# Binary feed-forward stage: FP32 products replaced by three BF16 products against sign weights, weights loaded one stage earlier

## The diff under test

Each FP32 value of x and of hidden is split into three BF16 pieces: the first is the value cast to BF16 (ScalarE), the second is the cast of what is left (GpSimd), and the third is what is then left (VectorE makes both differences). Signs are held in BF16, and every product becomes three BF16 matmuls that accumulate in the same PSUM tile. Pieces of hidden have three buffers, hidden and the PSUM tile of the down product two. TensorE runs the up product two sequences ahead of the down product. The weights get their SBUF tiles before the cross-attention, whose SyncE queue loads them in its second half, one load every fourth group of heads. The layer norm of a sequence is spread over later rounds of VectorE. The declarations and the reworked sign functions are left out below.

```diff
@@ -2160,6 +2160,10 @@
                     fetch_rel(b + 1, quad - 2)
                 if n >= 1:
                     fetch_band(n - 1)
+                if n >= QUADS // 2 and n % 4 == 0 and (n - QUADS // 2) // 4 < len(prefetch):
+                    to, source = prefetch[(n - QUADS // 2) // 4]
+                    sp.dma_start(to, source).then_inc(prefetched, 16)
+            sp.wait_ge(prefetched, 16 * len(prefetch))
...
+def ffn_binary(nc, shared, name, weights, out):
...
+        w1, w2, w1_rows, w2_rows, bias1, bias2 = (
+            weights[n] for n in ("w1", "w2", "w1_rows", "w2_rows", "bias1", "bias2"))
+        sign1, sign2 = buf.sb("sign1", [P, EC, HID], BF16), buf.sb("sign2", [P, FC, E], BF16)
...
-        hidden = buf.sb("hidden", [P, FC, S])
+        x_rest = buf.sb("x_rest", [P, EC * S])
+        x_parts = buf.sb("x_parts", [P, 2, PARTS, EC * S], BF16)
+        hidden = buf.sb("hidden", [P, 2, FC, S])
+        rest = buf.sb("rest", [P, 2, HALF * S])
+        parts = buf.sb("parts", [P, KEEP, PARTS, FC, S], BF16)
         x_bias, z_raw = buf.sb("x_bias", [S, E]), buf.sb("z_raw", [S, E])
         norm = Norm(buf, shared)
-        ps_x, ps_y, ps_w = buf.psum("ps_x"), buf.psum("ps_y"), buf.psum("ps_w")
...
         @block.tensor
         def _(pe):
             def turn_x(b):
-                pe.wait_ge(xs_ready, b + 1)
-                wait(pe, xT_ready, b)
+                wait(pe, x_less, b)
                 for c in range(EC):
-                    last = nc.tensor.transpose(ps_x[:, c * S:(c + 1) * S], xs[:, c * P:(c + 1) * P], ident[:S, :S])
+                    last = nc.tensor.transpose(ps_x[:, c * S:(c + 1) * S], x[:, b, c * P:(c + 1) * P], ident[:S, :S])
                 last.then_inc(xT_raw, 1)
 
             def up(b):
-                pe.wait_ge(xT_ready, b + 1)
+                pe.wait_ge(x_third, b + 1)
+                pe.wait_ge(x_second, b + 1)
                 for m in range(FC):
                     if m % HALF == 0:
                         wait(pe, gelu_done, 2 * (b - 1) + m // HALF + 1)
                     for c in range(EC):
-                        last = nc.tensor.matmul(ps_h[m // HALF][:, m % HALF * S:(m % HALF + 1) * S],
-                                                w1[:, c, m * P:(m + 1) * P], xT[:, c, :],
-                                                start=(c == 0), stop=(c == EC - 1))
+                        for k in range(PARTS):
+                            last = nc.tensor.matmul(ps_h[m // HALF][:, m % HALF * S:(m % HALF + 1) * S],
+                                                    sign1[:, c, m * P:(m + 1) * P], x_parts[:, b % 2, k, c * S:(c + 1) * S],
+                                                    start=(c == 0 and k == 0), stop=(c == EC - 1 and k == PARTS - 1))
                     if m % HALF == HALF - 1:
                         last.then_inc(h_raw, 1)
 
             def down(b):
-                wait(pe, scaled, b)
+                wait(pe, scaled, b - 1)
                 for m in range(FC):
                     if m % HALF == 0:
-                        pe.wait_ge(gelu_done, 2 * b + m // HALF + 1)
-                    last = nc.tensor.matmul(ps_y[:S, 0:E], hidden[:, m, :], w2[:, m, :], start=(m == 0), stop=(m == FC - 1))
-                    if m % HALF == HALF - 1:
-                        last.then_inc(y_raw, 1)
+                        pe.wait_ge(third, 2 * b + m // HALF + 1)
+                    for k in range(PARTS):
+                        last = nc.tensor.matmul(ps_y[b % 2][:S, 0:E], parts[:, b % KEEP, k, m, :], sign2[:, m, :],
+                                                start=(m == 0 and k == 0), stop=(m == FC - 1 and k == PARTS - 1))
+                last.then_inc(y_raw, 1)
 
             turn_x(0)
+            turn_x(1)
             pe.wait_ge(signs_ready, 1)
             up(0)
-            turn_x(1)
+            turn_x(2)
+            up(1)
             pe.wait_ge(signs_ready, 2)
             pe.wait_ge(diag_ready, 1)
             pe.wait_ge(ones_ready, 1)
             nc.tensor.matmul(ps_w[:S, 0:E], ones[:, 0:S], alpha2_diag[:], start=True, stop=True).then_inc(row_raw, 1)
-
-            def body(b, next, after):
-                if next is not None:
-                    up(next)
-                if after is not None:
-                    turn_x(after)
+            for b in range(B):
+                if is_batch(b + 3):
+                    turn_x(b + 3)
+                if is_batch(b + 2):
+                    up(b + 2)
                 down(b)
...
         @block.scalar
         def _(act):
-            def take_xT(b):
+            def take_x(b):
                 act.wait_ge(xT_raw, b + 1)
-                wait(act, h_raw, 2 * b)
-                nc.scalar.copy(xT[:], ps_x[:, 0:EC * S].rearrange("p (c s) -> p c s", c=EC)).then_inc(xT_ready, 1)
...
-                    last = nc.scalar.activation(hidden[:, m, :], ps_h[m // HALF][:, m % HALF * S:(m % HALF + 1) * S],
+                if b >= 2:
+                    act.wait_ge(h_raw, 2 * (b - 1))
+                nc.scalar.copy(x_parts[:, b % 2, 0], ps_x[:, 0:EC * S]).then_inc(x_first, 1)
+
+            def gelu(b, i):
+                act.wait_ge(h_raw, 2 * b + i + 1)
+                if b >= 2:
+                    act.wait_ge(less, 2 * (b - 2) + i + 1)
+                for m in range(HALF * i, HALF * i + HALF):
+                    last = nc.scalar.activation(hidden[:, b % 2, m, :], ps_h[i][:, m % HALF * S:(m % HALF + 1) * S],
                                                 ACT.Gelu, bias=bias1[:, m:m + 1], scale=alpha1[:, m:m + 1])
-                    if m % HALF == HALF - 1:
-                        last.then_inc(gelu_done, 1)
-
-            take_xT(0)
+                last.then_inc(gelu_done, 1)
+                act.wait_ge(gelu_done, 2 * b + i + 1)
+                if b >= KEEP:
+                    act.wait_ge(y_raw, b - KEEP + 1)
+                half = slice(HALF * i, HALF * i + HALF)
+                nc.scalar.copy(flat(parts[:, b % KEEP, 0, half, :]), flat(hidden[:, b % 2, half, :])).then_inc(first, 1)
...
+            gelu(0, 0)
+            gelu(0, 1)
+            take_x(2)
+            gelu(1, 0)
+            gelu(1, 1)
             act.wait_ge(row_raw, 1)
             nc.scalar.copy(alpha2_row[:], ps_w[:S, 0:E]).then_inc(row_ready, 1)
+            for b in range(B):
+                if is_batch(b + 3):
+                    take_x(b + 3)
+                if is_batch(b + 2):
+                    gelu(b + 2, 0)
+                    gelu(b + 2, 1)
...
+            def rest_of_x(b):
+                dve.wait_ge(x_first, b + 1)
+                wait(dve, x_third, b)
+                wait(dve, x_second, b)
+                nc.vector.tensor_tensor(x_rest[:], ps_x[:, 0:EC * S], x_parts[:, b % 2, 0], ALU.subtract).then_inc(x_less, 1)
+
+            def third_of_x(b):
+                dve.wait_ge(x_second, b + 1)
+                nc.vector.tensor_tensor(x_parts[:, b % 2, 2], x_rest[:], x_parts[:, b % 2, 1], ALU.subtract).then_inc(
+                    x_third, 1)
+
+            def rest_of_hidden(b, i):
+                half = slice(HALF * i, HALF * i + HALF)
+                dve.wait_ge(first, 2 * b + i + 1)
+                wait(dve, third, 2 * (b - 1) + i + 1)
+                nc.vector.tensor_tensor(rest[:, i], flat(hidden[:, b % 2, half, :]), flat(parts[:, b % KEEP, 0, half, :]),
+                                        ALU.subtract).then_inc(less, 1)
+
+            def third_of_hidden(b, i):
+                half = slice(HALF * i, HALF * i + HALF)
+                dve.wait_ge(second, 2 * b + i + 1)
+                nc.vector.tensor_tensor(flat(parts[:, b % KEEP, 2, half, :]), rest[:, i],
+                                        flat(parts[:, b % KEEP, 1, half, :]), ALU.subtract).then_inc(third, 1)
+
+            def add_residual(b):
+                dve.wait_ge(y_raw, b + 1)
+                if b >= 1:
+                    dve.wait_ge(z_ready, b)
+                nc.vector.tensor_tensor(z_raw[:], ps_y[b % 2][:S, 0:E], alpha2_row[:], ALU.mult).then_inc(scaled, 1)
+                dve.wait_ge(scaled, b + 1)
+                dve.wait_ge(x_bias_ready, b + 1)
+                wait(dve, norm.x_ready, b)
+                nc.vector.tensor_tensor(norm.z[:], z_raw[:], x_bias[:], ALU.add).then_inc(z_ready, 1)
+                norm.take_stats(nc, dve, b, z_ready, b + 1, passed)
+
+            take_signs(0, w1, sign1)
+            rest_of_x(0)
             take_means(alpha1, w1_rows, E, alpha1_sum, alpha1_ready)
+            third_of_x(0)
+            rest_of_x(1)
+            take_signs(1, w2, sign2)
+            third_of_x(1)
             take_means(alpha2, w2_rows, HID, alpha2_sum, alpha2_ready)
...
             last.then_inc(diag_ready, 1)
+            for b in (0, 1):
+                rest_of_hidden(b, 0)
+                if b == 0:
+                    rest_of_x(2)
+                third_of_hidden(b, 0)
+                rest_of_hidden(b, 1)
+                third_of_hidden(b, 1)
```

(175 more changed lines are left out.)

3 lines of the change are left out of this document (removed).

## The computation

```python
def _L1_ffn_ref(x, w1, b1, w2, b2):
    def _binarize(w):
        alpha = jax.lax.stop_gradient(jnp.mean(jnp.abs(w), axis=1, keepdims=True))
        bw = alpha * jnp.sign(w)
        return w + jax.lax.stop_gradient(bw - w)
    h = jnp.einsum('bsd,hd->bsh', x, _binarize(w1)) + b1
    h = jax.nn.gelu(h, approximate=False)
    return jnp.einsum('bsh,dh->bsd', h, _binarize(w2)) + b2
...
x = _layernorm(x + _L1_xattn_ref(x, ctx_1024, ...), axis=-1)
x = _layernorm(x + _L1_ffn_ref(x, L1_ffn_w1, L1_ffn_b1, L1_ffn_w2, L1_ffn_b2), axis=-1)
```

## Where the time went without the edit

| what | value |
|---|---|
| median of 3 runs | 1926.92 us (1925.13 to 1930.23) |
| profiled execution, its own time | 1926.43 us |
| span of the profiled execution | 1924.6 us |
| granted TensorE clock over the span | 0.965 |
| busy over the span | PE 1699.2, PEld 1275.2, DVE 1310.4, ACT 1000.7, POOL 765.4 us |
| 1840 to 1880 us | PE 40.00, PEld 35.05, DVE 11.05, ACT 18.42, POOL 9.51 us |

### Profiler output for the unedited kernel

One profiled execution on the slowest core, in us unless ns is written; L12 is line 12 of the kernel. 1 busy time (PEld: TensorE's weight loads), 2 busy tenths in 40 slices (PEclk: granted clock), 3 DMA queues, 4 the chain that ended last, 5 costly groups with the idle time before them and its releaser, 6 DMA issues. The chain is left out here.

```text
span 1924.6 us, 48598 instructions
## 1 busy us (share of the span) xinstructions
PE 1699.2 (88%) x16548; PEld 1275.2 (66%) x16548; DVE 1310.4 (68%) x4860; ACT 1000.7 (52%) x3354; POOL 765.4 (40%) x1377
## 2 busy tenths in 40 slices
PE   2999999999868988985999799669999999998698
PEld 2666666666435655653999577547777777776687
DVE  1999999999344555554788577457777777777322
ACT  1666666666413443445333355367676767674343
POOL 1334444444311111110111465257777777775122
PEclk9999999999879999997999899879999999999899
DMA  8723424323324222210000000266666666662200
GB/s 216 248 105 110 136 95 148 106 89 127 128 66 133 69 68 71 68 36 2 2 1 2 1 2 2 59 140 174 166 170 170 171 169 168 169 171 67 95 18 18
DMA packets 215883, 190.20 MB, mean 99 GB/s; under 512 B 148452, under 2 KB 190260, under 8 KB 215636
## 3 DMA queue, kind: packets, MB, share of 16 engines
q1 hardware_dynamic: 192916, 136.08, 25.7%
q10 hardware_dynamic: 22720, 51.00, 9.2%
HBM read 94.42 MB, written 76.28 MB: 89 GB/s over the span
## 5 line engine op out<-in xcount | busy, mean ns | idle before, releaser
L2483 POOL TENSOR_SCALAR l1xa_probs<-l1xa_probs,l1xa_inverse,l1xa_gain 112x282 f32<-112x282 f32 (+2 forms) x768 | 347.3, 471 | 160.3 <-DVE l1xa_inverse L2410 160.3
L1588 DVE TENSOR_REDUCE l0xa_less_old<-l0xa_ps_r 112x2 f32<-112x750 f32 x128 | 114.3, 936 | 115.8 <-PE l0xa_ps_r L1408 115.6
L2337 ACT ACTIVATE l1xa_probs<-l1xa_ps_s,l1xa_neg_max 112x282 f32<-112x282 f32 (+1 forms) x512 | 191.7, 386 | 0.0
L1078 DVE MATCH_REPLACE8 l0sa_left<-l0sa_top,l0sa_left 128x112 f32<-128x112 f32 x672 | 167.0, 259 | 0.7 <-issue 0.5
L1134 POOL TENSOR_TENSOR l0sa_probs<-l0sa_kept,l0sa_exps 128x448 f32<-128x448 f32 x64 | 65.1, 1018 | 256.1 <-issue 188.0
L2417 DVE COPY l1xa_probsT<-l1xa_ps_r 128x448 f32<-128x448 f32 x256 | 143.3, 616 | 19.6 <-PE l1xa_ps_r L2222 17.1
L2337 ACT ACTIVATE l1xa_probs<-l1xa_text,l1xa_neg_max 112x77 f32<-112x77 f32 x256 | 93.3, 364 | 116.7 <-DVE l1xa_neg_max L2402 116.7
L2222 PE MATMUL l1xa_ps_r<-all_ident,l1xa_probs 112*96 112x112 f32 (+2 forms) x1024 | 134.3, 277 | 14.6 <-DVE l1xa_probsT L2417 7.1
L1076 DVE MAX8 l0sa_top<-l0sa_left 128x8 f32<-128x112 f32 x672 | 136.3, 262 | 0.3
L888 PE MATMUL l0sa_ps_r<-l0sa_audio,ctxp_w_k_audio 128*128 128x282 f32 x512 | 136.4, 405 | 0.2
L896 PE MATMUL l0sa_ps_r<-ctxp_w_v_audio,l0sa_audio 128*126 128x512 f32 (+1 forms) x288 | 135.7, 599 | 0.4
(11 more groups left out here) (270 smaller groups left out, 3995.9 us busy)
## 6 DMA issues: line engine op xcount, KB each, us to landing
scratch_k<-l0sa_keys SPq DMA_DIRECT2D x32, 750.0 KB, 4.1
l1xa_kT<-scratch_k ACTq DMA_DIRECT2D x64, 375.0 KB, 4.7
scratch_v_audio<-l0sa_values SPq DMA_DIRECT2D x32, 504.0 KB
scratch_rel<-l1xa_rel SPq DMA_DIRECT2D x32, 444.5 KB, 6.7
l1xa_v<-scratch_v_audio ACTq DMA_DIRECT2D x32, 384.0 KB
l1xa_skew<-scratch_rel SPq DMA_DIRECT2D x32, 269.5 KB, 3.4
scratch_spread<-l1xa_probs SPq DMA_DIRECT2D x64, 134.8 KB, 5.7
l0xa_context<-in_ctxT SPq DMA_DIRECT2D x16, 375.0 KB, 3.7
```

The lines of the kernel that those rows point to most:

```text
L1078: ins = nc.vector.match_replace(left[:, n % 2, i, :], top8[:, n % 2, i, r, :], source[:, i, :], TAKEN)
L1588: nc.vector.tensor_reduce(less_old[:, b % 2, first:first + NQ + 1:NQ], banks(("query", n, half))[:S, :, 0:CTX], AX_X, ALU.max, negate=True ...
L2337: last = nc.scalar.activation(probs[:, n % PROBS, h, to:end], sources[j], ACT.Exp, bias=neg_max[:, n % 2, j, h:h + 1], accum_out=total[:, ...
L2483: last = nc.gpsimd.tensor_scalar(at, at, inverse[:, n % 2, j, h:h + 1], gain[:, j:j + 1], ALU.mult, ALU.mult)
```

## Forecast, written ahead of the run

It took a VectorE-GpSimd loop to bound the last stage: start near 1806, first round 4, 13 x 7.0 = 91, tail 12 to 13 us, span ending near 1914 against 1924.6; time 1917 us, range 1905 to 1927 us.

## Measured

Run time went down by 0.53%.

| | before | after |
|---|---|---|
| median of 7 runs | 1926.92 us | 1919.37 us (1909.34 to 1922.44) |
| ratio of the times | | 0.9947, 95% interval 0.9929 to 0.9966 |
| profiled execution, its span | 1926.43, 1924.6 us | 1920.17, 1918.4 us |
| last norm of the cross-attention | 1781.27 us | 1786.72 us |
| from there to the end | 143.3 us | 131.7 us |

The time fell by about 0.5% by the ratio, which is not the quotient of the two medians (0.9961, within the same interval). The last stage lost 11.6 us, and the stages ahead of it gave 5.4 us back in the profiled execution.

The account below looks back on a forecast made before the run.

Parts of the forecast that it names:

- Pace passes to VectorE and GpSimd, 7.0 us a round: Last stage: a loop between VectorE and GpSimd sets the pace, 7.0 us a sequence, hardly under TensorE's old 7.42 us.
- TensorE at 5.5 to 6.4 us: Last stage: with three BF16 passes for each FP32 matmul, TensorE falls from 7.42 to about 5.5 to 6.4 us a sequence.
- Both layers: TensorE's matmuls per sequence: 48 of 112 columns take 3.0 us, 24 of 256 columns take 3.4 us or less.
- The terms of the round: One sequence through VectorE and GpSimd: split with norm, residual to bias add, casts, last subtraction and semaphores sum to 7.0 us.
- the split of x with a norm: Per sequence, VectorE makes the rest and third piece of x and applies a norm: about 1.3 us.
- from residual to bias add: Per sequence, residual, statistics, rstd and bias add take 3.4 us, with the 0.40 us copy gone.
- the two casts: GpSimd casts hidden only after the bias add, each an estimated 0.7 us at 448 columns, from 0.43 us at 256.
- the last subtraction with its waits: End of the round: VectorE's last subtraction of 448 columns adds 0.62 us, semaphores 0.2 us.
- Start and tail: Last stage: VectorE's loop starts near 1806, first round 4 us, serial tail of three norms 12 to 13 us, span ends near 1914.
- their landing of 11.0 us: Start of the last stage: the loads, moved earlier, lose their 11.0 us landing, though VectorE's signs, means and splits stay.
- The prefetch may cost the stage before 1 us: Cross-attention, the stage ahead of the last: loading the weights there may cost it 1 us.
- The path to slower, TensorE at half clock and 1965 us: Last stage: TensorE, partly idle, drops to half clock, 5.5 us become 11, time about 1965 us; chance of slower overall 0.10.

Follow-up runs that it names:

- prefetch alone: The FP32 kernel before with only the six weight loads moved into the cross-attention: 1915.04 us, ratio to before 0.9938; again, 1914.82 us, 0.9949.
- BF16 loop alone: The changed kernel with its loads put back at the start of the last stage: 1920.73 us, ratio to before 0.9944; again, 1916.64 us, 0.9951.
- order turned around: The changed kernel with VectorE's rests and GpSimd's casts of hidden put ahead of residual, norm and bias add: 1910.7 us, ratio to before 0.9889.
- two products of three: The changed kernel with the third piece's matmuls left out in both layers, all pieces still made: 1920.92 us, ratio to before 0.9944.

## Looking back

### Why the prediction held, and the steps that missed

The main cause of the outcome: the BF16 loop took TensorE off the path that sets the end, but put on it a chain between VectorE and GpSimd of nearly the same length. One sequence takes 7.08 us where it took 7.42 us. The last stage (from the last norm of the cross-attention to the end) still lost 11.6 us, 143.3 to 131.7 us, and the starts of its norms tell where:

- The first ten intervals between norms, full rounds, brought 3.3 us.
- The last five, where the splitting of new sequences runs out, took 23.0 us where they took 33.7 us, and brought 10.7 us.
- The start gave 7.3 us back. With the BF16 loop and the loads left in the stage, its first norm came 40.1 us after the last one of the stage ahead, against 32.8 us before; the loop now begins two sequences ahead and applies a norm two rounds late.
- The loads moved out brought 5.0 us of that back (35.2 us).

So the loop with its splits was worth 6.6 us there (143.3 to 136.7 us with the loads left in the stage), and moving the loads another 5.0 us. Ahead of the stage the profiled execution lost 5.4 us (its span fell from 1924.6 to 1918.4 us, the median from 1926.92 to 1919.37 us): 4.3 us in the first sequence of the cross-attention and 1.6 us after it, less 0.4 us won earlier. In the second profile of the change, on another chip, the first sequence took as long as before (110.5 us), and the span was 1914.0 us.

- **Pace passes to VectorE and GpSimd, 7.0 us a round: right, 7.08 us.** With the third product left out in both layers the round stayed at 7.08 us, even though some matmuls ran at half rate. With the rests and casts of hidden put ahead of the residual and the norm, nothing else changed, the round fell to 6.03 us and the last stage to 119.1 us, and the kernel took 1910.7 us (ratio to before 0.9889). So it is the order, in which GpSimd's casts wait for rstd and bias, and not the amount of work on either engine.
- **TensorE at 5.5 to 6.4 us: right,** 2.53 + 2.79 us and 0.41 us of transposes, 5.7 us. Both layers were put too high, at 3.0 and 3.4 us.
- **The terms of the round: several were off and cancelled, so that the sum fits is in part luck.** They were put at 1.3 us for the split of x with a norm, 3.4 us from residual to bias add, 1.4 us for the two casts and 0.8 us for the last subtraction with its waits, 6.9 us that were called 7.0. The trace has 1.2, 3.9, 1.0 and 1.0 us. The casts were an estimate from a copy. From residual to bias add, GpSimd's two steps for rstd were taken at 0.22 and 0.57 us, as before, and took 0.43 and 0.80 us, where they run while VectorE subtracts two SBUF tiles. In the last three norms of the changed kernel, where nothing is subtracted beside them, they are back at the old times:

```profile
1911.24 0.22 POOL L145 TENSOR_SCALAR l1ff_rstd<-l1ff_mean_var 112x1 f32<-112x1 f32 x1 [1.92 <-DVE l1ff_mean_var L135]
...
1911.55 0.57 POOL L147 TENSOR_TENSOR l1ff_rstd<-l1ff_rstd,all_minus_half 112x1 f32<-112x1 f32 x1
```

The Trainium skill, "GPSIMD Engine Reference", section "Specifications", says that GpSimd shares its SBUF interfaces with VectorE, with contention when a VectorE instruction has two SBUF inputs; the trace agrees.
- **Start and tail: right.** VectorE's loop was put 23.3 us behind the stage's start (1806 against 1782.7 us) and began 22.3 us behind it (1810.45 against 1788.2 us). The first round was put at 4 us and took 4.2; the 13 rounds after it were put at 91 us and took 91.1 us. The tail of three norms was put at 12 to 13 us and took 12.7 us (1905.7 to 1918.4 us). The loads were said to lose their landing of 11.0 us; put back alone, they cost the stage 5.0 us, with VectorE waiting 6.0 us for the first of them (6.1 us before).
- **"The prefetch may cost the stage before 1 us": the step that missed, though the net came out near it.** From its first to its last norm the cross-attention took 439.2 and 438.4 us with the change, 0.7 to 2.0 us more than the 437.7 and 437.2 us before. But it took 435.4 and 434.9 us with the prefetch alone and 436.5 and 434.9 us with the BF16 loop alone. So the loads cost 2 to 4 us there (with the order turned around and with two products of three, 443.6 and 442.9 us stood there), as VectorE waited up to 4.0 us at a time for skew fetches, in all four profiles with the BF16 loop and the loads at these places and in neither with the loads alone; 1 to 3 us came back in that stage for a reason that the prediction did not have and no run isolates.
- **What the prediction did not part: who earns the gain.** It had one sum for both and no price for either. The FP32 kernel with nothing but the prefetch was at 0.9938 and 0.9949, the BF16 loop without the prefetch at 0.9944 and 0.9951, and both at 0.9947 and 0.9935; the intervals overlap, and no run shows the whole to be faster than a part. In the last stage they do add up: 143.3 or 142.1 us before, 137.0 and 136.9 with the prefetch, 136.7 and 139.9 with the BF16 loop, 131.7 and 132.2 with both. Of the 5 us more that both win there, 2 to 4 us are what the loads cost the cross-attention beside the BF16 loop.
- **The path to slower, TensorE at half clock and 1965 us: did not occur.** The granted clock was 1.00 from 1815 to 1890 us, although TensorE was busy only 60.8 of those 75 us. With a third of the matmuls left out it was busy 51.4 us and the clock was 0.88, at no cost in time. (By its own terms, 13 rounds of 11 us in place of 7.0, the time would have been about 1969 us.)

### What to carry to other kernels

When a change takes work off the engine that sets the pace, write down the serial chain through the helpers that it puts in, one round long, and compare it with the old pace: here 7.08 against 7.42 us, and the engine's own 5.7 us was no guide. Count the start and the end apart from the rounds, since here they moved by 7.3 and 10.7 us and the rounds by 3.3 us. Then look at the order on the helpers: work that a later round needs, put ahead of the norm of an earlier one, was worth more (12.6 us in the stage) than the cheaper matmuls with their splits (6.6 us). Measure the parts of a double change alone: here neither part could be told from both by its time.

### What the runs showed of the hardware that was not expected

- A VectorE add of 256 columns with both inputs in SBUF took 0.42 us in the change and 0.83 us with the order turned around, where GpSimd's casts ran beside it. The Trainium skill, "SBUF — State Buffer", section "Who interferes with whom", names this pair, two SBUF inputs on VectorE and a GpSimd instruction that reads SBUF; the trace agrees, with 0.41 us for one add.
- The sequences of the cross-attention that no load touches took 31.6 to 31.95 us before and 31.6 to 31.7 us in most sequences of every kernel that has the weights' tiles placed ahead of that stage (from first to last norm 437.7 and 437.2 us against 434.9 to 436.5 us where no load was late). No run took the placing alone, so its cause is open.
- A load of 1 MB (the median of two) landed after 6.8 and 6.3 us in the two profiles of the FP32 kernel with the loads moved, and after 7.8 and 8.5 us in the two of the changed kernel, at the same places of the same stage. What in the BF16 kernel could slow it was not found.
